# A ring of four scaled Hadamard tiles made by GpSimd, and two buffers for each input of the Hadamard products of z

**Profiler page.** How to read it: one execution, slowest core, us unless ns; L and a number is a source line. 1 busy time by engine, 2 the same in 40 slices (tenths; PEclk the granted TensorE clock), 3 DMA queues, 4 the chain that set the end, 5 groups by cost and what they waited for, 6 DMA issues and landing times.

```text
span 3641.4 us, 53378 instructions; the slowest of 8 cores (3618.0 to 3641.4 us)
## 1 busy us (share of the span) xinstructions
PE 3365.1 (92%) x15296; PEld 1507.4 (41%) x15296; DVE 1998.8 (55%) x2655; ACT 1283.1 (35%) x2143; POOL 1939.7 (53%) x1465
## 2 busy tenths in 40 slices
PE   2899888898999999999999999998999999899776
PEld 2343333343444444444444444443444444344332
DVE  7677676668444444444444444446363454745766
ACT  5343444342333333333333333333343323222332
POOL 4635344364554545554555545455454566767453
PEclk9889999999999999999999999999999999999888
DMA  6344655454444444444444444455453566767798
GB/s 218 114 125 142 177 150 167 153 148 168 139 120 124 121 123 139 125 129 126 114 133 139 117 127 120 124 149 190 133 193 122 192 219 209 259 211 264 210 237 229
DMA packets 196727, 582.57 MB, mean 160 GB/s; under 512 B 20576, under 2 KB 115040, under 8 KB 151904
## 3 DMA queue, kind: packets, MB, share of 16 engines
q1 hardware_dynamic: 172096, 524.36, 43.6%
q0 software_dynamic: 2048, 33.56, 5.9%
q10 hardware_dynamic: 22304, 21.26, 2.5%
HBM read 465.85 MB, written 180.36 MB: 177 GB/s over the span
## 4 chain that ended last, share of the span: by engine, by line
PE 74%; DMA 10%; DVE 7%; issue 5%; SPq 2%; ACT 2%; POOL 1%; DVEq 0%; ACTq 0%; POOLq 0%
PE ps L650 71%; DMA out<-f 3%; DMA zin<-z 3%; PE ps_s L599 1%; DVE bset L900 1%; PE ps_s L604 1%; DMA f<-acc 1%; DMA raw<-wj 1%; DVE stats L1000 1%; ACT re L681 1%; SPq L419 1%; DVE f L934 1%; SPq L418 1%; DVE re L922 1%; DMA f<-x 0%
## 5 line engine op out<-in xcount | busy, mean ns | idle before, releaser
L650 PE MATMUL ps<-bset,wring 128*128 128x512 bf16 x14336 | 3273.2, 385 | 82.8 <-DVE bset L900 28.1
L517 POOL TENSOR_TENSOR wring<-raw 128x512 bf16<-128x512 f32 x1280 | 1740.4, 1388 | 1405.4 <-PE ps L650 1203.0
L650 PEld LDWEIGHTS ps<-bset,wring 128*128 128x128 bf16 x14336 | 1415.1, 99 | 1836.4 <-issue 258.0
L1052 DVE TENSOR_TENSOR stg<-ps,stg 128x512 f32<-128x512 f32 x256 | 176.7, 690 | 624.7 <-PE ps L650 601.7
L839 ACT COPY stg<-ps 128x512 f32<-128x512 f32 x256 | 149.5, 584 | 853.2 <-PE ps L650 853.2
L794 ACT CAST wring<-raw 128x512 bf16<-128x512 f32 x512 | 289.3, 619 | 299.6 <-DMA raw<-wj 252.7
L1081 DVE TENSOR_TENSOR stg<-stg,ps 128x512 f32<-128x512 f32 x256 | 175.3, 685 | 191.6 <-PE ps L650 191.5
L1065 DVE TENSOR_TENSOR stg<-ps,stg 128x512 f32<-128x512 f32 x256 | 176.2, 688 | 185.4 <-PE ps L650 181.7
L1097 DVE TENSOR_TENSOR stg<-ps,stg 128x512 f32<-128x512 f32 x240 | 165.3, 689 | 157.0 <-PE ps L650 156.9
L532 POOL TENSOR_TENSOR f<-f,stg 128x512 f32<-128x512 f32 x96 | 127.3, 1335 | 228.3 <-DVE stg L1090 168.2
L1076 DVE TENSOR_TENSOR stg<-stg,ps 128x512 f32<-128x512 f32 x256 | 174.9, 683 | 131.0 <-PE ps L650 126.4
(11 more groups left out here) (70 smaller groups left out, 1346.5 us busy)
## 6 DMA issues: line engine op xcount, KB each, us to landing
raw<-wj SPq DMA_DIRECT2D x192, 1024.0 KB, 6.3
acc<-f SPq DMA_DIRECT2D x48, 1024.0 KB, 4.3
wdb<-wd POOLq DMA_DIRECT2D x64, 512.0 KB, 6.3
y<-yst SPq DMA_DIRECT2D x256, 128.0 KB, 2.5
wbf<-wdb SPq DMA_DIRECT2D x64, 512.0 KB, 6.7
bset<-y SPq DMA_DIRECT2D x32, 1024.0 KB, 10.7
f<-acc SPq DMA_DIRECT2D x32, 1024.0 KB, 6.2
z<-zhl SPq DMA_DIRECT2D x64, 256.0 KB, 4.2
```

What stands on the lines that cost most here:

```text
L517: s_ws.inc(e.tensor_tensor(wring[j % 2][:, w * 1024 + u * 512:w * 1024 + (u + 1) * 512], raw[u][:, a * 512:(a + 1) * 512], raw[u][:, b * 5 ...
L650: ins = e.matmul(bank(n, role)[:], wring[j % 2][:, w * 1024 + k * 128:w * 1024 + (k + 1) * 128], b5d[:, b, h, k, :], start=(first and k == ...
L1052: s_w.inc(e.tensor_tensor(mw[n % 2], bank(n, 1)[:], mw[n % 2], op=ALU.add))
```

**Starting point.**

| what | value |
|---|---|
| time, median of 3 runs | 3647.32 us |
| profiled execution: its own time | 3643.21 us |
| profiled execution: span of its slowest core (core 3) | 3641.4 us |
| TensorE (PE) busy over the span | 3365.1 us, 92% |
| first and last z2 product | 317.4 and 812.4 us |
| load of `zin`, issue to landing: min, median, max | 3.0, 4.6, 9.1 us |
| starts of four z2 products in a row | 399.55, 405.37, 412.92, 419.22 us |
| starts of the `zin` loads between them | 400.22, 407.22, 413.60 us |
| GpSimd's weight sum of 128x512, mean of 1280 | 1388 ns |
| GpSimd (POOL) busy over the span | 53% |

**Reference program.**

```python
xn = layernorm(x)
q, k, v = xn @ Wq.T + bq, xn @ Wk.T + bk, xn @ Wv.T + bv
kv = cumsum((elu(k) + 1) * v, axis=1)
s = (((elu(q) + 1) * kv) * 128 ** -0.5) @ Wo.T + bo

z = fwht(xn * SU_ug) / 64          # the Hadamard products of z; fwht over 2048 = 128 x 16
u = silu(z @ W_gate.T * (Wscale_gate * 64)) * (z @ W_up.T * (Wscale_up * 64))
y = fwht(u * SU_dp) / 64
f = y @ W_down.T * (Wscale_dp * 64)
out = x + s * silu(f)
```

**Patch.** The 16 scaled tiles `h128su`, made once by VectorE in `constants`, are gone. GpSimd makes each scaled tile when it is due, two per quad, into a ring of four (`hsu`), for the z1 products of the next quad; z1 product i waits for tile i, and tile i for z1 product i - 4. `zx` and `zin` become two buffers each, with a semaphore for each buffer, and their loads are started two ahead.

```diff
-                h128su = x_.enter_context(nc.sbuf_tensor("h128su", [128, 16 * 128], BF16))
...
-            zx = sbq("zx", [128, 512], BF16)
-            zout = [sbq("zout0", [128, 512], BF16)]
-            h128su_hold = sbq("h128suh", [128, 2048], BF16)
-            zout.append(sbq("zout1", [128, 512], BF16))
+            zx = [sbq(f"zx{i}", [128, 512], BF16) for i in range(2)]
+            zout = [sbq(f"zout{i}", [128, 512], BF16) for i in range(2)]
+            hsu = sbq("hsu", [128, 4 * 128], BF16)
...
-            zin = sbq("zin", [128, 1024], BF16)
+            zin = [sbq(f"zin{i}", [128, 1024], BF16) for i in range(2)]
...
+            def scaled(n):
+
+                for s in (1, 4):
+                    if (n + 1, s) in PLAN and PLAN[(n + 1, s)][0] == "z1":
+                        i = PLAN[(n + 1, s)][1]
+                        if i >= 4:
+                            e.wait_ge(s_z1m.h, i - 3)
+                        j = z1_source(i)[1]
+                        s_hsu.inc(e.tensor_scalar(hsu[:, (i % 4) * 128:(i % 4 + 1) * 128], h128b, suc[:, j:j + 1], 0.0,
+                                                  op0=ALU.mult, op1=ALU.add))
...
                 accumulate(n - 1)
+                scaled(n)
...
-                    if i == 0:
-                        e.wait_ge(s_der.h, 2)
+                    e.wait_ge(s_hsu.h, i + 1)
                     if b is None:
-                        e.wait_ge(s_zx.h, 16 * (ZX[i] + 1))
-                        rhs = zx[:]
+                        e.wait_ge(s_zx[ZX[i] % 2].h, 16 * (ZX[i] // 2 + 1))
+                        rhs = zx[ZX[i] % 2][:]
...
-                    s_z1m.inc(e.matmul(dst[:], h128su[:, j * 128:(j + 1) * 128], rhs, start=True, stop=True))
+                    s_z1m.inc(e.matmul(dst[:], hsu[:, (i % 4) * 128:(i % 4 + 1) * 128], rhs, start=True, stop=True))
                 elif k == "z2":
-                    e.wait_ge(s_zin.h, 16 * (i + 1))
-                    e.matmul(dst[:], k16b, zin[:, 0:512], start=True, stop=False)
-                    s_z2m.inc(e.matmul(dst[:], k16b, zin[:, 512:1024], start=False, stop=True))
+                    e.wait_ge(s_zin[i % 2].h, 16 * (i // 2 + 1))
+                    e.matmul(dst[:], k16b, zin[i % 2][:, 0:512], start=True, stop=False)
+                    s_z2m.inc(e.matmul(dst[:], k16b, zin[i % 2][:, 512:1024], start=False, stop=True))
...
-                        load_zx(ZX[i] + 1)
+                        load_zx(ZX[i] + 2)
                 elif k == "z2":
                     e.wait_ge(s_z2m.h, i + 1)
-                    load_zin(i + 1)
+                    load_zin(i + 2)
...
                     load_zx(0)
+                    load_zx(1)
                 if n == 12:
                     load_zin(0)
+                    load_zin(1)
...
-                e.scalar_tensor_tensor(usc, usc, R2048, sudc, op0=ALU.mult, op1=ALU.mult)
-                for j in range(16):
-                    ins = e.tensor_scalar(h128su[:, j * 128:(j + 1) * 128], h128b, suc[:, j:j + 1], None, op0=ALU.mult)
-                s_der.inc(ins)
+                s_der.inc(e.scalar_tensor_tensor(usc, usc, R2048, sudc, op0=ALU.mult, op1=ALU.mult))
```

More of the change, by code:

```diff
@@ L218, in build_program @@
         s_ctx = sem("ctx_"); s_ctxd = [sem(f"ctxd{i}") for i in range(2)]
-        s_zx = sem("zx_"); s_z1m = sem("z1m"); s_zhi = sem("zhi_"); s_zlo = sem("zlo_")
+        s_zx = [sem("zx_0"), sem("zx_1")]; s_hsu = sem("hsu_"); s_z1m = sem("z1m"); s_zhi = sem("zhi_"); s_zlo = sem("zlo_")
         s_zs = [sem("zs0"), sem("zs1")]
-        s_zin = sem("zin_"); s_z2m = sem("z2m"); s_zo = sem("zo"); s_zos = [sem("zos0"), sem("zos1")]
+        s_zin = [sem("zin_0"), sem("zin_1")]; s_z2m = sem("z2m"); s_zo = sem("zo"); s_zos = [sem("zos0"), sem("zos1")]
         s_sg = sem("sg"); s_p0 = sem("p0"); s_pd = sem("pd"); s_u = sem("u"); s_h1 = sem("h1"); s_ye = sem("ye"); s_ys = [sem("ys0"), sem("ys1")]
@@ L736, in load_zx @@
                     c, j, _b = z1_source(list(ZX)[k])
-                    e.dma_start(zx[:], xr_d[1 - c % 2, c // 2][:, (j % 8) * 512:(j % 8 + 1) * 512]).then_inc(s_zx.h, 16)
+                    e.dma_start(zx[k % 2][:], xr_d[1 - c % 2, c // 2][:, (j % 8) * 512:(j % 8 + 1) * 512]).then_inc(s_zx[k % 2].h, 16)
             def load_zin(i):
-                if i == 64:
+                if i >= 64:
                     return
@@ L746, in load_zin @@
                         e.wait_ge(s_zs[b].h, 128 * (c + 1))
-                e.dma_start(zin[:].rearrange("p (b t) -> p b t", b=2),
-                            z1_d[:, s * 128:(s + 1) * 128, c * 512:(c + 1) * 512].rearrange("b p t -> p b t")).then_inc(s_zin.h, 16)
+                e.dma_start(zin[i % 2][:].rearrange("p (b t) -> p b t", b=2),
+                            z1_d[:, s * 128:(s + 1) * 128, c * 512:(c + 1) * 512].rearrange("b p t -> p b t")).then_inc(s_zin[i % 2].h, 16)
             def evacuate(n, s):
```

**Predicted.** TensorE was taken to bound the stage from 330 to 780 us, busy 394.5 of 450 us. From 3647 us, 32 us for zin waits and 2 us for the prologue came off: 3613 us, range 3592 to 3642.

**Effect.** Faster: a run takes 1.2% less time than it did.

The changed kernel took 3599.18 us (median) against 3644.49 us for the kernel before: the ratio is 0.9877, with a 95% interval from 0.9838 to 0.9917, so 1.2% or about 45 us less. The profiled execution took 3601.81 us; its slowest core was core 1, with a span of 3599.9 us.

The account below looks back on a forecast made before the run.

Parts of the forecast that it names:

- the 42.6 us in which TensorE waited for the right side of the second Hadamard product: Stage from 330 to 780 us: 24 waits for zin loads, 42.6 us in all, expected to vanish nearly whole.
- about 1 us: With one zin buffer, a load was said to start about 1 us behind the product before it.
- a quarter of the 42.6 us: Second Hadamard products of z: share of the removed zin wait expected to return as TensorE waits for VectorE.
- the forecast of 32 us from the waits: Second Hadamard products of z: about 32 us gained from the 42.6 us after a quarter turns into VectorE waits.
- 2 us in the prediction: Prologue: VectorE loses 16 scalings, 39.9 to about 46.4 us, of which 2 us counted as gain.
- forecast (34 us): Whole kernel: 32 us from the zin waits and 2 us from the prologue, taking 3647 to 3613 us.
- The second zx buffer: zx loads: they show no wait worth the name, so their second buffer brings nothing.
- GpSimd's ring: GpSimd's 64 small tiles, each due a quad later, in an engine less than half busy: no cost.
- The slower outcome that the prediction named: Ring tiles delay weight sums or first product, 0.7 us in each of 32 quads; zin gain eaten: about 3672 us.
- 22 us: GpSimd's 64 small tiles, estimated at 0.35 us each, a quarter of a 1388 ns weight sum.
- ScalarE's waits at the new columns of z: Part of the slower outcome: ScalarE waits at each new column for z stores it asks for half a quad earlier.

**Why the prediction was right, and which terms of it were off.**

**The main cause: the zin loads start one product earlier.** The prediction said that the 42.6 us in which TensorE waited for the right side of the second Hadamard product would vanish nearly whole, since a load that starts two ahead has a whole quad (some 13 us) instead of the 5.8 to 7.6 us between two products. That was right. In the changed kernel the wait is gone, and the stretch of these products fell from 493.9 to 459.9 us (median of the cores). With nothing undone but the start of these loads the wait was back at 42 us, the stretch at 496.1 us, and the ratio to the kernel before went from 0.9877 to 0.9974. About four fifths of the gain (0.97 of 1.23%) hang on the early start of these loads.

Two things made a load late, and one wait of the kernel before shows both. The zin loads are started by ScalarE's program, in its order: this one started at 422.38 us, 3.2 us behind the product at 419.22 us. It then took 9.1 us to land, the longest of all 64, and the next product waited for it (timeline of ScalarE's queue, and then of TensorE):

```profile
422.38 0.37 ACTq L747 DMA_DIRECT2D zin<-z  x1
```

```profile
419.22 0.38 PE L595 MATMUL ps_s<-zin,mats_s 128*128 128x512 bf16 x1
...
425.04 1.89 PE L650 MATMUL ps<-bset,wring 128*128 128x512 bf16 x8
431.64 0.59 PE L595 MATMUL ps_s<-zin,mats_s 128*128 128x512 bf16 x1 [4.71 <-DMA zin<-z]
```

Of the 24 loads that TensorE waited for, 13 started 2.5 to 6.0 us behind the product before them, where the prediction had counted about 1 us; 25.4 us of the waiting are theirs. The other 11 started 0.7 to 1.3 us behind it but took 5.1 to 9.0 us to land, and make up 17.2 us. Two ahead covers both: in the changed kernel one load took 13.5 us to land, longer than any before, and was not waited for.

**How much comes back as other waits: too small in the prediction.** It counted a quarter of the 42.6 us, about 11 us, as turned into waits for VectorE. In fact idle time in the stretch fell only by 22.1 us (59.0 to 36.9 us, on the slowest core of each profiled execution), so some 20 us came back, nearly half (18 us by the medians of the cores, 58.5 to 33.9 us of idle time): waits for VectorE's combinations rose from 9.8 us in this stretch to 17.9 us, and those for ScalarE's bank copy, hardly there before, to 11.1 us. The prediction had VectorE in mind and left this copy by ScalarE out.

**The clock: a term that the prediction did not have.** It worked out only waits. But TensorE's busy time for the same 1933 matmuls fell as well, from 436.0 to 426.2 us, because its granted clock rose from 0.97 to 0.99. The medians of the cores say the same: 436.1 us before, 425.6 us in the changed kernel, and 435.4 us with only the zin loads late again. Behind the wait shown above the clock fell (windows of TensorE in the kernel before: us, busy us, granted clock, DMA share, GB/s):

```profile
420.00:430.00 10.00, 6.93 (x33) 0.98 0.89 219
430.00:440.00 10.00, 8.36 (x28) 0.68 0.63 184
```

The first product after the wait took 0.59 us where the one at 419.22 us took 0.38 us: part of that window ran at the lower level, 1.2 GHz, after idling. Of the 10 us windows of this stretch, cut at full tens, nine stood below 1.00 in the kernel before (0.68 to 0.98), eight of them at its five longest waits for zin, of 3.2 to 5.5 us; in the changed kernel three did (0.83, 0.94 and 0.89). So the forecast of 32 us from the waits met the measured 34 us of the stretch partly by luck: it had 10 us too much from idle time and left out 10 us from the clock, and the two errors cancelled. The Trainium skill, "TensorE: Matmul & The Clock Gate", section "HAM oscillation — how this bites in real kernels", describes a kernel whose waits for a DMA bring the clock down again and again; this trace agrees, with 0.68 behind a wait of 4.71 us.

**The prologue: 2 us in the prediction, about 8 us measured.** It took most of VectorE's 16 scalings (39.9 to 46.4 us) to fill time that would have been idle anyway. But VectorE's chain of layer-norm statistics sets the prologue's pace: without them VectorE went on 10.0 us earlier and the first main product started 8.4 us earlier (99.9 for 108.35 us, medians of the cores). With the scalings put back alone, unused, that product started at 108.35 us again. On five cores of the kernel before, the scalings themselves had taken 9.6 us and the small constants ahead of them 5.5 us; on the other three, the slowest core among them, it was 6.5 and 9.2 us. In the changed kernel the constants took 5.5 us on every core. That makes 6 of the 11 us by which the gain (45 us) was larger than forecast (34 us); the interval of the ratio reaches from 30 to 59 us, so these 11 us are themselves not clear of the noise. How much of the 8.4 us reaches the end is settled less well: the slowest core's time with the scalings back (3596.17 us) is no longer than the changed kernel's, but 7.6 us longer than that of the kernel with only the zx loads undone, which ran beside it (3588.6 us), within intervals of 0.2 to 0.4%; the medians over all cores say 5.0 to 9.7 us.

**No cost and no gain where none was expected.** The second zx buffer brings nothing: with its load one ahead again the ratio is 0.9879. GpSimd's ring costs nothing: with the ring alone left the ratio is 0.9982 (0.9937 to 1.0028). The slower outcome that the prediction named, 3672 us with weight sums and first products held up by the ring, did not arise (its own terms, 32 quads at 0.7 us on 3647 us, give 3669 us; it prices the rest nowhere). No wait of TensorE names the ring, although its products took up to 2.4 us each, 372 ns at the median and 553 ns in the mean, so 34.7 us in all where the prediction had 22 us. GpSimd itself waited 51.9 us, in 12 waits, for TensorE to free a place of the ring, and that too cost nothing that shows. ScalarE's waits at the new columns of z did arise: in the changed kernel it waited 6.6 us in all, three times, for stores of z before it could go on to a copy of z2. The ring's worth lies in room: it takes 1024 bytes per partition where 16 tiles took 4096, and the second zin and zx buffers take just those 3072 bytes.

**What stays open.** The parts above add up to 8.4 + 34.0 = 42.4 us, and the medians of the cores' spans in the two profiled executions differ by 48.5 us (3628.2 to 3579.7 us). The rest lies outside these two stretches; the granted clock differs there from core to core and from execution to execution, but what it makes of the 6 us is not shown. Why some loads took twice as long to land as others is not shown either.

**What to carry to other kernels.**

Where a side product waits for its own load, look at who starts that load and when: a load started by an engine that is late with other work is late too, and some loads take twice as long to land as most; starting it two products ahead, with a second buffer, took the whole wait away. Price such a wait by both of its halves: part of the idle time returns as waits for the next engines (here nearly half), and the clock that falls behind long waits gives some back (here 10 us). Small instructions on an engine that sets the pace of a prologue cost nearly their full length (8.4 of 10.0 us here), however slight they look beside the span.

**What the runs showed of the hardware that had not been expected.**

Small operations of VectorE took many times as long as others of the same shape while GpSimd ran its own operations back to back. On three cores of the kernel before, its slowest among them, the scalings of small constants from 31 to 40 us took 1.0 to 2.2 us each, one like this (timeline of VectorE):

```profile
38.68 1.33 DVE L991 SCALAR_TENSOR_TENSOR cols_s<-cols_s 128x64 f32<-128x64 f32 x1
```

On its other five cores and on all cores of the changed kernel they took 5.5 us together instead of 9.2, and in the changed kernel's timeline, with GpSimd at the same work, they alternate between 0.16 to 0.18 us and 1.0 to 2.1 us:

```profile
33.80 0.16 DVE L999 TENSOR_SCALAR der<-cols_s 128x16 f32<-128x16 f32 x1
33.88 1.24 DVE L1000 TENSOR_SCALAR der<-cols_s 128x16 f32<-128x16 f32 x1
```

GpSimd was at sums of 2.1 us each (128x1024) up to 33.8 us, and then at weight sums of 1.2 to 1.3 us (five in 6.13 us before and in 6.65 us after). So the time that the scalings took in the prologue, 6.5 to 9.6 us, is more than 16 times the 242 ns of their median on the core shown, 3.9 us. The Trainium skill, "SBUF — State Buffer", section "Who interferes with whom", says that VectorE and GpSimd share a pair of ports, and that where both need it one of them holds it for a whole instruction while the other waits; the 1.24 to 1.33 us agree with the length of one weight sum. No run here takes GpSimd's work away, so it is not shown.

The early clock differed between cores of one execution: from 120 to 170 us it was 0.79 to 0.82 on six cores of the changed kernel's profiled execution and 1.00 on two, and the time from the first main product to the first z1 product was 68.5 to 73.1 us on the six and 61.7 and 61.8 us on the two. Starts of later work are therefore compared above only between cores of like clock.
